# First stage of an eight-core sequence kernel: one pool of eight PSUM banks, 32-row tiles, and a turn in which the outputs come before the state's sums

### What does this kernel compute?

```python
def taylor_exp(x):                       # x: (b, h, l, f) -> (b, h, l, 1 + f + f*f)
    x2 = (x[..., :, None] * x[..., None, :]).reshape(*x.shape[:-1], f * f) / r2
    return jnp.concatenate([ones, x / rrd, x2 / rd], axis=-1)

def step(carry, xs):                     # one chunk of 128 tokens
    S, z = carry
    qi, ki, vi = xs
    attn = jnp.einsum('bhid,bhjd->bhij', qi, ki) * mask
    num = jnp.einsum('bhij,bhje->bhie', attn, vi) + jnp.einsum('bhid,bhde->bhie', qi, S)
    den = attn.sum(-1) + jnp.einsum('bhid,bhd->bhi', qi, z)
    yi = num / (den[..., None] + EPS)
    S = S + jnp.einsum('bhjd,bhje->bhde', ki, vi)
    z = z + ki.sum(2)
    return ((S, z), yi)
...
x = x + _L0_attn_ref(_layernorm(x, axis=-1), L0_attn_Wq, L0_attn_Wk, L0_attn_Wv, L0_attn_Wo)
x = x + _L0_ffn_ref(_layernorm(x, axis=-1), L0_ffn_w_gate, L0_ffn_w_up, L0_ffn_w_down)
...
```

### Which lines change?

All eight banks form one pool, and the table `BANKS` gives each block fixed banks. Each chunk's differences and scores become one block of four banks each, in row tiles of 32 rows (16 of them used) without masked copies; the outputs are one block over four banks, and the linear part of the state is multiplied in 32x32 tiles, head by head, from a plain state array. The sums for the state are two parts in place of three. In the turn all blocks of one array shape stand together, and `out` stands before `jn`.

```diff
-    JOINS = [(0, 7), (7, 14), (14, UNITS)]
+    PER_BANK = 7
+    JOINS = [(0, 2 * PER_BANK), (2 * PER_BANK, UNITS)]
...
-        qbT_own = Halves(st, "qbT_own", [P, NG, PAIR, P])
-        kbT = Halves(st, "kbT", [P, NG, P])
-        pk = st.sb("pk", [P, 2, 2, BLK])
-        S = [st.sb(f"S{i}", [P, H * VA + SPARE]) for i in range(2)]
-        SB = [st.sb(f"SB{i}", [P, NG, G * VA]) for i in range(2)]
+        qb, kb = Halves(st, "qb", [P, NG, P]), Halves(st, "kb", [P, NG, P])
+        pk = [st.sb(f"pk{i}", [P, G, BLK]) for i in range(2)]
+        S = [st.sb(f"S{i}", [P, UNITS * VA]) for i in range(2)]
...
-        ring = st.ps("ring", [P, 3, BLK])
-        sc = st.ps("sc", [P, 2, BLK])
-        ob = st.ps("ob", [P, 2, BLK])
-        jn = st.ps("jn", [P, BLK])
+        banks = st.ps("banks", [P, 8, BLK])
...
-        TURN = [("sc", 1, 0), ("xT", 3, 0), ("out", 0, 0), ("p", -1, 0), ("jn", 0, 0), ("a", 1, 0), ("a", 1, 1),
-                ("sc", 1, 1), ("out", 0, 1), ("a", 1, 2), ("a", 1, 3), ("bk", 2, 0), ("jn", 0, 1), ("bq", 2, 0),
-                ("qk", 3, 0), ("v", 3, 0), ("jn", 0, 2), ("yT", 0, 0), ("v", 3, 1), ("yT", 0, 1)]
+        TURN = [("a", 1, 0), ("sc", 1, 0), ("out", 0, 0), ("jn", 0, 0), ("jn", 0, 1), ("bk", 2, 0), ("bq", 2, 0),
+                ("xT", 3, 0), ("p", -1, 0), ("yT", 0, 0), ("yT", 0, 1), ("qk", 3, 0), ("v", 3, 0), ("v", 3, 1)]
+
+        BANKS = {("a", 0): (0, 1, 2, 3), ("sc", 0): (4, 5, 6, 7), ("out", 0): (0, 1, 2, 3),
+                 ("jn", 0): (4, 5), ("jn", 1): (6,), ("bk", 0): (7,), ("bq", 0): (0,), ("xT", 0): (1,), ("p", 0): (2,),
+                 ("yT", 0): (3,), ("yT", 1): (4,), ("qk", 0): (5,), ("v", 0): (6,), ("v", 1): (7,)}
...
                 def rest_of_queries(n):
                     dve.wait_ge(q_moved, n + 1)
-                    for i in range(PAIR):
-                        last = dve.scalar_tensor_tensor(qbT_own.rest[:, :, i, :], qbT[n % 2][:, :, :],
-                                                        count[:, PAIR_MASK + i:PAIR_MASK + i + 1],
-                                                        qbT_own.high[:, :, i, :].bitcast(F32), ALU.mult, ALU.subtract)
-                    last.then_inc(q_rest, 1)
+                    dve.tensor_tensor(qb.rest[:, :, :], place_of("bq", 0).rearrange("p (j t) -> p j t", t=P),
+                                      qb.high[:, :, :].bitcast(F32), ALU.subtract).then_inc(q_rest, 1)
...
-                STEPS = [(sum_keys, 1, ()), (products, 1, ()), (sum_products, 1, ()), (rest_of_x, 3, ()),
-                         (take_opposite, 1, ()), (scale, 0, (0,)), (add, -1, ()),
-                         (keep_causal, 1, (0,)), (add_state, 0, (0,)), (norm, 4, ()), (scale, 0, (1,)),
-                         (rest_of_keys, 2, ()), (add_state, 0, (1,)), (keep_causal, 1, (1,)), (rest_of_queries, 2, ()),
-                         (add_state, 0, (2,)), (last_products, 3, ()), (rest_of_y, 0, (0,)),
-                         (rest_of_y, 0, (1,))]
+                STEPS = [(sum_keys, 1, ()), (products, 1, ()), (sum_products, 1, ()), (take_opposite, 1, ()),
+                         (keep_causal, 1, (0,)), (norm, 4, ()), (scale, 0, (0,)), (scale, 0, (1,)),
+                         (add_state, 0, (0,)), (keep_causal, 1, (1,)), (add_state, 0, (1,)), (rest_of_keys, 2, ()),
+                         (rest_of_queries, 2, ()), (rest_of_x, 3, ()), (add, -1, ()), (rest_of_y, 0, (0,)),
+                         (rest_of_y, 0, (1,)), (last_products, 3, ())]
...
-                def turned_a(n, part):
-                    pair, r = part // ROW_TILES, part % ROW_TILES
-                    act.wait_ge(a_ready, 2 * n + pair + 1)
+                def turned_a(n):
+                    act.wait_ge(a_ready, n + 1)
                     if n >= 2:
-                        act.wait_ge(out_ready, 2 * (n - 1))
-                    own = qaT[n % 2][:, pair * HALF:pair * HALF + HALF, :].rearrange("p (j c) t -> p j c t", j=2)
-                    act.activation(own[:, :, r * PAIR:r * PAIR + PAIR, :],
-                                   ring[:, BANK["a", n, part], :].rearrange("p (j c t) -> p j c t", j=2, t=P),
-                                   ACT.Square).then_inc(a_moved, 1)
+                        act.wait_ge(out_ready, n - 1)
+                    for pair in range(2):
+                        own = qaT[n % 2][:, pair * HALF:pair * HALF + HALF, :].rearrange("p (i j) t -> p i (j t)", i=PAIR)
+                        act.activation(own, pair_of("a", 0, pair), ACT.Square).then_inc(a_moved, 1)
...
                 def differences(n, part):
-                    if part % ROW_TILES:
-                        return
-                    to = [bank("a", n, part + r) for r in range(ROW_TILES)]
+                    to = [bank("a", n, 0, i) for i in range(G)]
                     pe.wait_ge(w_differ, 1)
                     pe.wait_ge(q_rest, n + 1)
-                    for k, queries in enumerate((qbT_own.high, qbT_own.rest)):
-                        for r in range(ROW_TILES):
-                            rows = slice(r * HALF_ROWS, (r + 1) * HALF_ROWS)
-                            last = pe.matmul(to[r], differ[rows, :],
-                                             queries[rows, part:part + 2, :, :].rearrange("p j i t -> p (j i t)"),
+                    for k, queries in enumerate((qb.high, qb.rest)):
+                        for i in range(G):
+                            rows = slice(i * W, i * W + F)
+                            last = pe.matmul(to[i], differ[rows, :], queries[rows, :, :].rearrange("p j t -> p (j t)"),
                                              start=k == 0, stop=k == 1, skip_group_check=True)
                     last.then_inc(a_ready, 1)
...
-                def scores(n, half):
-                    if half == 0:
-                        pe.wait_ge(q_rest, n + 1)
-                        pe.wait_ge(k_rest, n + 1)
-                    if 2 * n + half > 0:
-                        pe.wait_ge(squared, 2 * n + half)
-                    for b in range(2):
-                        j = 2 * half + b
-                        for part, (keys, queries) in enumerate(((kbT.high, qbT_own.high), (kbT.high, qbT_own.rest),
-                                                                (kbT.rest, qbT_own.high))):
-                            for r in range(ROW_TILES):
-                                rows = slice(r * HALF_ROWS, (r + 1) * HALF_ROWS)
-                                last = pe.matmul(sc[:, r, b * PAIR * P:(b + 1) * PAIR * P], keys[rows, j, :],
-                                                 queries[rows, j, :, :].rearrange("p i t -> p (i t)"),
-                                                 start=part == 0, stop=part == 2, skip_group_check=True)
+                def scores(n, part):
+                    to = [bank("sc", n, 0, i) for i in range(G)]
+                    pe.wait_ge(q_rest, n + 1)
+                    pe.wait_ge(k_rest, n + 1)
+                    for j in range(NG):
+                        for k, (keys, queries) in enumerate(((kb.high, qb.high), (kb.high, qb.rest),
+                                                             (kb.rest, qb.high))):
+                            for i in range(G):
+                                rows = slice(i * W, i * W + F)
+                                last = pe.matmul(to[i][:, j * P:j * P + P], keys[rows, j, :], queries[rows, j, :],
+                                                 start=k == 0, stop=k == 2, skip_group_check=True)
                     last.then_inc(sc_ready, 1)
...
                     if n > 0:
                         last.then_inc(weights_read, 1)
                         pe.wait_ge(s_done, NJ * n)
-                        pe.wait_ge(a_moved, NG * n + NG)
-                        for s, b, h, to in heads:
-                            multiply_by_columns(pe, to, qaT[n % 2][:, h, :], columns(S[n % 2], h), False, False)
-                        for b in range(2):
-                            j = half * 2 + b
-                            to = ob[:, b, 0:G * WIDE].rearrange("p (s v) -> p s v", v=WIDE)[:, :, 0:VA]
-                            last = multiply_by_columns(pe, to, qbT[n % 2][:, j, :], SB[n % 2][:, j, :], False, True)
+                        pe.wait_ge(a_moved, 2 * n + 2)
+                        for i, j, h in places:
+                            multiply_by_columns(pe, of(i, j), qaT[n % 2][:, i * NG + j, :], columns(S[n % 2], h),
+                                                False, False)
+                        for j in range(NG):
+                            for c in range(0, P, Q):
+                                for i in range(G):
+                                    rows = slice(i * W, i * W + W)
+                                    last = pe.matmul(of(i, j)[c:c + Q], qbT[n % 2][rows, j, c:c + Q],
+                                                     columns(S[n % 2], H + j)[rows], start=False, stop=True,
```

(74 more changed lines are left out.)

119 lines of the change are left out of this document (48 added, 71 removed).

### What did one profiled run look like?

The page is one execution under the profiler, slowest core; times in us unless marked ns, Lnnn a source line. Parts: engine busy times, 40 slices in busy tenths (PEclk is TensorE's granted clock), DMA queues, the critical chain, the costliest instruction groups (busy, mean ns, idle before and its releaser), DMA issues. The chain is left out here.

```text
span 1745.5 us, 54413 instructions; the slowest of 8 cores (1734.5 to 1745.5 us)
## 1 busy us (share of the span) xinstructions
PE 1611.9 (92%) x23846; PEld 1180.7 (68%) x23846; DVE 1353.1 (78%) x2264; ACT 947.2 (54%) x1448; POOL 394.2 (23%) x311
## 2 busy tenths in 40 slices
PE   5999999999999999779999989999696999999988
PEld 4777777877778777668888966777682444444443
DVE  6887787877777777658888846777588899999927
ACT  4444444444444444256555455665471678887772
POOL 1000000000000000058888746654300000000101
PEclk9999999999999999889999999999795999999999
DMA  5000000000000000110000000000046143434000
GB/s 161 3 4 15 16 14 15 16 14 15 15 12 3 4 3 4 55 51 1 1 1 1 1 22 1 1 1 1 27 163 122 33 63 62 63 63 60 11 2 13
DMA packets 33754, 49.27 MB, mean 28 GB/s; under 512 B 6968, under 2 KB 25152, under 8 KB 32064
## 3 DMA queue, kind: packets, MB, share of 16 engines
q1 hardware_dynamic: 33520, 45.80, 11.5%
HBM read 32.21 MB, written 12.32 MB: 26 GB/s over the span
## 5 line engine op out<-in xcount | busy, mean ns | idle before, releaser
L2193 DVE TENSOR_REDUCE soft_pm<-soft_ring 128x1 f32<-128x1024 f32 x256 | 310.3, 1222 | 30.6 <-PE soft_ring L2257 25.4
L2179 ACT ACTIVATE x_X<-soft_ring 128x1024 f32<-128x1024 f32 x256 | 262.3, 1025 | 100.5 <-PE soft_ring L2267 97.9
L562 ACT ACTIVATE tay_qaT<-tay_ring 128x512 f32<-128x512 f32 x128 | 69.6, 597 | 212.3 <-PE tay_ring L654 212.3
L2294 PE MATMUL soft_acc<-x_X,x_V 128*32 128x256 f32 x2048 | 164.7, 394 | 1.7 <-ACT x_X L2179 0.8
L572 ACT ACTIVATE tay_pk<-tay_sc 128x1024 f32<-128x1024 f32 x64 | 65.7, 1027 | 88.3 <-PE tay_ob L111 88.0
L2267 PE MATMUL soft_ring<-soft_q,soft_k 50*128 50x512 f32 x384 | 96.0, 497 | 0.0
L798 POOL TENSOR_TENSOR tay_piece<-tay_piece,tay_inv 128x256 f32<-128x256 f32 (+1 forms) x18 | 11.0, 610 | 368.5 <-DVE tay_inv L794 368.5
L2257 PE MATMUL soft_ring<-soft_k,soft_q 48*128 48x512 f32 x384 | 88.9, 461 | 1.9 <-DVE soft_pm L2193 1.9
L2294 PEld LDWEIGHTS soft_acc<-x_X,x_V 128*32 128x32 f32 x2048 | 40.5, 108 | 67.7 <-issue 60.4
L111 PE MATMUL tay_ob<-tay_S,tay_qaT 128*32 128x65 f32 x3968 | 71.7, 220 | 10.1 <-issue 10.0
L111 PE MATMUL tay_jn<-tay_vt,tay_ka 128*32 128x65 f32 x3968 | 76.8, 222 | 2.1 <-DVE tay_S L459 2.0
(11 more groups left out here) (418 smaller groups left out, 4742.0 us busy)
## 6 DMA issues: line engine op xcount, KB each, us to landing
soft_k<-k SPq DMA_DIRECT2D x72, 128.0 KB, 4.2
k<-x_parts SPq DMA_DIRECT2D x16, 512.0 KB, 4.0
x_X<-in_x SPq DMA_DIRECT2D x3, 1024.0 KB, 15.9
quantized<-tay_piece SPq DMA_DIRECT2D x18, 128.0 KB, 2.3
ffn_quant<-quantized SPq DMA_DIRECT2D x6, 384.0 KB, 5.3
soft_q<-q SPq DMA_DIRECT2D x72, 32.0 KB, 3.8
x_k<-k SPq DMA_DIRECT2D x18, 128.0 KB, 3.5
x_we<-in_We SPq DMA_DIRECT2D x8, 256.0 KB
```

What stands on the lines that cost most here:

```text
L562: act.activation(own[:, :, r * PAIR:r * PAIR + PAIR, :], ring[:, BANK["a", n, part], :].rearrange("p (j c t) -> p j c t", j=2, t=P), ACT.S ...
L2179: act.activation(pk[:, t % 2, 2 * half:2 * half + 2, :], ring[:, SLOT["sc", t, half], :, :], ACT.Exp).then_inc(exp_done, 1)
L2193: dve.tensor_reduce(pm[h % 2][:, qt, kb:kb + 1], ring[:, SLOT["max", h, qt, kb], :, :], axis=AX.XY, op=ALU.max).then_inc(max_done, 1)
L2294: last = pe.matmul(acc[h % 2][CG * j:CG * j + CG, QUERIES[part]], g.V[:, tile, h, :], pk[:, t % 2, j, QUERIES[part]], start=s == 0 and par ...
```

### How fast was the old version?

| | |
|---|---|
| time, median of 3 runs | 1743.78 us (1742.96 to 1792.94) |
| profiled execution, span of the slowest core | 1745.5 us |
| spans of all cores | 1734.5 to 1745.5 us |
| TensorE matmul / weight load busy | 1611.9 us (92%) / 1180.7 us (68%) |
| VectorE busy | 1353.1 us (78%) |
| ScalarE busy | 947.2 us (54%) |
| GpSimd busy | 394.2 us (23%) |
| granted TensorE clock, 40 to 740 us / 740 to 1745 us | 0.99 / 0.94 |

### What was predicted before the run?

The prediction took TensorE to bound the changed stage; its terms were summed to about -1.4 us a turn, -45 us over 32 turns, less a little for the ends, giving 1702 us, range 1668 to 1748.

### What happened to the run time?

Change in run time: +9.0%.

The changed kernel takes 1903.34 us (median of four runs, 1901.09 to 1908.82). Compared with the kernel before, the ratio is 1.090, 95% interval 1.084 to 1.096: 9% slower. The profiled execution has a span of 1907.1 us. The time is lost in the first stage: on the slowest core TensorE's last matmul of it ends at 885.2 us, where it ended at 732.3 us (rather than at about 720 us, as told above). That is 153 of the 162 us between the two profiled executions. The rest takes 1021.9 us where it took 1013.1; on six of the eight cores it takes 1009 to 1012 us.

What follows compares the result with a forecast made beforehand.

Steps and rivals of the forecast that it cites:

- What bounds the stage: First stage: TensorE bounds it, busy 96.44 of 100 us at full clock; VectorE, at 78.00, shouldn't take over.
- differences: Blocks of 512-column matmuls: four row tiles share a step instead of two, 1.25 to 0.57 us, -0.7 us a turn.
- scores: Twelve steps of 128 columns stay near 0.11 us each; two blocks become one and a wait goes, -0.5 us a turn.
- linear part: Linear part of the state: 128 passes of 65 columns in 32x32 tiles take 1.0 to 1.95 us, -0.4 us a turn.
- changes of shape: TensorE's turn: fewer changes of array shape, 0.1 to 0.2 us each, -0.6 us a turn.
- new waits: Values, differences, scores and outputs follow each other through the same banks: +0.7 us a turn.
- ring of bank waits: TensorE waits for ScalarE's squaring or VectorE's scaling: turn 22.4 us, kernel 1775 us; slower by over 2% given 0.14.

### Why the kernel became slower, and where the prediction was right and wrong

The forecast was 1702 us, with a range of 1668 to 1748; the kernel took 1903.3 us. The main cause: TensorE runs out of instructions. In each turn the change puts 544 short matmuls, each with a weight load, in one row. 128 of them with their loads are used up in 1.2 to 2.0 us, but packets of that many instructions follow each other 3.6 to 4.2 us apart in such a row, and never less than 3.2 us, so TensorE stands for up to 2 us at most blocks. These pauses take 145.7 us of the first stage, where they took 14.5 us before. The 131 us more are the largest term of the 153 us by which this stage grew. Before, runs of 144 (16 of them with 260 columns), 56 and 48 matmuls were separated by projections and other long ones.

Five facts show it. The pauses come every 127 or 128 matmuls, through the middle of like ones, while the kernel before took in as many blocks in the same time (125, now 124, from 60 to 700 us) and paused 16 times. With 32 matmuls of 260 columns a turn in place of 128 of 65, the kernel took 1825.7 us in place of 1903.3, though the array time of these grew. With 2.77 us of useless long matmuls added in each turn, between outputs and sums, it grew by 26 to 37 us in place of 83. The old kernel, with its old tiles, banks and order, got 42 to 50 us of pauses in place of 8 to 15 when 32 of its matmuls a turn were cut into 128, and took 1801.8 us. And with the fewer, wider matmuls and the sums moved behind the projection, but the new tiles and the pool of banks kept, the kernel took 1777.6 us: of the 157 us that lay between the changed kernel and the kernel before (1746.4 us, run beside it), 126 came back.

The second cause is the granted clock. It is 0.91 on the slowest core from 60 to 700 us, where it was 1.00 before, and falls to 0.50 (1.2 in place of 2.4 GHz) for some us at a time; then 128 matmuls of the sums take 3.84 us in place of 2.04. The windows of the changed kernel show such a stretch behind a row of pauses (busy us of PE, PEld, DVE, ACT, POOL, clock, DMA share, GB/s):

```profile
448.00:450.00 2.00, 0.09 (x8) 0.00 (x0) 0.00 (x0) 0.00 (x0) 0.73 (x2) 1.00 0.16 55
...
456.00:458.00 2.00, 0.44 (x30) 0.44 (x33) 0.39 (x1) 0.00 (x0) 0.00 (x0) 1.00 0.00 0
458.00:460.00 2.00, 2.00 (x62) 1.91 (x52) 1.83 (x2) 0.12 (x1) 0.00 (x0) 0.67 0.03 8
460.00:462.00 2.00, 2.00 (x12) 2.00 (x11) 1.87 (x5) 1.74 (x4) 0.00 (x0) 0.50 0.00 0
```

With the wider matmuls and the sums moved, but the new tiles kept, the clock of the stage was 0.99 on all cores, so the tiles by themselves don't lower it. The clock went with TensorE's idle time, whatever that came from. From 60 to 700 us, in this order: the kernel before, the one with both edits just named, the changed one, and one in which the wider matmuls came with x and the projection ahead of the sums:

```profile
60.00:700.00 640.00, 619.09 (x15771) 500.60 (x15774) 497.72 (x974) 289.88 (x490) 34.80 (x54) 1.00 0.04 10
60.00:700.00 640.00, 569.83 (x15779) 487.83 (x15771) 455.82 (x892) 245.58 (x393) 34.72 (x54) 0.99 0.04 10
60.00:700.00 640.00, 516.53 (x15703) 453.91 (x15704) 362.73 (x707) 210.26 (x334) 34.77 (x54) 0.91 0.04 10
60.00:700.00 640.00, 477.04 (x11623) 397.91 (x11619) 348.91 (x693) 184.72 (x294) 33.60 (x52) 0.91 0.03 9
```

The last had only 53 to 61 us of pauses, but long waits for VectorE, and its clock was as low as the changed kernel's. That idle time lowers the clock is a reading of these rows; no run set the clock alone. A second thing is not explained by it: with the sums moved but the outputs left as they are, some cores stood at 0.81 for up to 630 us, through stretches without idle time, and ended 58 us behind others of the same execution. In the changed kernel cores 4 and 5, the slowest, had about 115 us of this too, and 9 us of their time behind the first stage go with it. What sets it is open.

Point by point:

- **What bounds the stage.** Predicted: TensorE. Right in that neither VectorE nor ScalarE took over; both have more idle time than before. But TensorE's array was no longer the limit, being busy for 83% of the time in place of 96%.
- **The savings.** Predicted: differences -0.7, scores -0.5, linear part -0.4, changes of shape -0.6, new waits +0.7, in sum about -1.4 us (the terms as listed give -1.5), so 20.0 us a turn. With the sums behind the projection one turn at full clock lasted 445.95 - 422.11 = 23.84 us, and its pauses 0.45 + 1.72 + 1.66 = 3.83 us; without them it is 20.0 us. That the sum is met is in part luck: the waits were 0.4 us smaller than forecast and the savings smaller too. At full clock the differences took 0.74 us in place of 1.25 (-0.5), the scores 1.49 in place of 0.80 + 1.19 (-0.5), and the linear part 3.34 - 1.66 = 1.68 us without its pause in place of 1.98 (-0.3). The reasons given held: four row tiles shared a step, and a step of 128 columns lasted 0.11 us as one of 256 had.
- **The bank waits.** Predicted at +0.7 us; they were about 0.3 us (9.8 us in 29 turns).
- **The missed step.** The prediction priced the 128 short passes of the linear part, and all the others, by array time: 1.0 to 1.95 us. It left out that instructions must arrive, a term put at nothing that measured +4.2 us a turn, and it took the full clock for granted, which cost about 2 us more. 384 + 160 short matmuls behind each other at 0.010 to 0.015 us each ask for a block of 256 instructions every 1.2 to 2.0 us. The trace of before held the warning: pauses with no wait, up to 1.8 us long and 14.5 us in all, in the outputs, the longest run of short matmuls that it had. The prediction didn't ask what they were.
- **The way to the other side.** Named was a ring of bank waits that would make the turn 22.4 us and the kernel 1775 us. In the changed kernel it didn't arise. With x and the projection put between outputs and sums long bank waits came (35.7 + 14.2 us for the scaling, 57.7 us for the rest of x, 2027.5 us).
- **The sum.** -1.6 us a turn of array work and changes of shape, +4.2 us of pauses and about +2 us of lower clock give the +4.6 us between the mean turns, 22.1 and 26.7 us. The first and third terms are estimates: the 22.1 us of before without its 0.5 us of pauses, less the 20.0 us above, which is one turn of another order; and the 26.7 us without 4.7 us of pauses, less the same 20.0 us. Over 31 turns 4.6 us are 143 of the 153 us by which the stage grew.

### What carries over to other kernels?

Count instructions as well as columns: where hundreds of matmuls of 65 columns stand in a row, ask how many TensorE uses up between two deliveries (at best one of 256 instructions in 3.2 us here), and spread long matmuls between them or make them wider and fewer, even if some columns are zeros. Idle time in the middle of a block of like instructions that no wait explains, at equal counts, is the sign to look for before such blocks are put together. When blocks are moved to break such a run, check what their banks held: a bank fresh from the block ahead turns a pause into a wait (2027.5 us here).

### What did the runs show of the hardware that was not expected?

- A row of short matmuls was supplied with 256 instructions in 3.6 to 4.2 us, and in no trace did two packets of TensorE's instructions begin less than 3.2 us apart. Slack wasn't used to fetch ahead: from 432.6 to 443.3 us of the changed kernel no packet began. The first pause of the run shown came after 146 matmuls (8 of differences, 48 of scores, 90 of outputs), although TensorE had used only 65 in the 9 us before them. The Trainium skill, "Runtime: NRT & Kernel Launch", section "Instruction fetch mechanics", gives TensorE room for 2048 instructions; so large a stock didn't show here, and the measurement decides.
- 32x32 tiles over four row and four column groups ran at about 0.010 us for each recorded matmul of 65 columns (an estimate: 88 in about 0.9 us, the 1.10 us of the row less the 0.2 us that the last one is under way), against 0.015 us in 128x32 tiles (128 in 2.04 us): a gain far smaller than four, and the pauses ahead of these tiles (48.1 us up to 850 us) took more than it gave.
- A matmul of 128 columns with a weight load of 128 columns took as long in sequence as one of 256 columns, 0.11 us.
- Cores that ran the same program in the same execution were granted 0.87 and 0.94 and ended 58 us apart. The slower ones stood at 0.81 for about 630 us, also where TensorE was busy for 100 of 100 us; neighbouring cores (0 and 1, 4 and 5) had it alike.
